# A ninth table picked by products, rows in a ring, and the layers' steps among the next duo's dots

**Trace summary.** How to read it: one execution, slowest core, us unless ns; L and a number is a source line. 1 busy time by engine, 2 the same in 40 slices (tenths; PEclk the granted TensorE clock), 3 DMA queues, 4 the chain that set the end, 5 groups by cost and what they waited for, 6 DMA issues and landing times.

```text
span 423.4 us, 7302 instructions
## 1 busy us (share of the span) xinstructions
PE 372.8 (88%) x2848; PEld 346.2 (82%) x2848; DVE 217.3 (51%) x361; ACT 170.2 (40%) x408; POOL 293.1 (69%) x295
## 2 busy tenths in 40 slices
PE   0548899999989999999999997999989997999447
PEld 0547799898979899988999897989989897989336
DVE  2759593915394364916393548526392548511011
ACT  1144275315622275316532472217613472327311
POOL 5778777777777777777777877777777877772000
PEclk9979699999998999999999999899999999999859
DMA  8999413496247924484258615691345615210220
GB/s 190 196 264 247 114 54 113 135 79 134 64 149 96 118 79 133 113 85 122 90 148 92 124 51 164 93 150 52 94 138 94 123 51 162 77 56 20 82 57 2
DMA packets 37391, 46.61 MB, mean 110 GB/s; under 512 B 19551, under 2 KB 29415, under 8 KB 37358
## 3 DMA queue, kind: packets, MB, share of 16 engines
q1 hardware_dynamic: 25891, 26.00, 33.6%
q0 software_dynamic: 9216, 18.89, 15.4%
q10 hardware_dynamic: 2251, 1.26, 1.1%
HBM read 37.27 MB, written 8.86 MB: 109 GB/s over the span
## 4 chain that ended last, share of the span: by engine, by line
PE 39%; POOL 31%; issue 10%; DMA 8%; DVE 7%; SPq 3%; ACTq 1%; ACT 1%
POOL rows L304 31%; PE dot_ps L351 12%; PE pick_ps L331 11%; PE tail_ps L376 6%; DVE onehot L440 5%; PE tail_ps L384 4%; DMA rows<-in_tbl,idx 3%; DMA rows<-in_tbl 3%; PE feat_ps L317 3%; PE tail_ps L370 2%; SPq L221 2%; DMA scratch<-dots 1%; DVE parts L465 1%; PE tail_ps L389 1%; ACTq L203 1%
## 5 line engine op out<-in xcount | busy, mean ns | idle before, releaser
L304 POOL DMA_INDIRECT rows<-in_tbl,idx x288 | 292.2, 1015 | 90.2 <-issue 85.1
L440 DVE TENSOR_TENSOR onehot<-ids_bc,row_int 125x512 fp32r<-125x512 int32 x256 | 161.8, 695 | 62.3 <-PE pick_ps L331 55.3
L331 PE MATMUL pick_ps<-onehot,parts 125*128 125x256 f32 x1024 | 143.6, 300 | 20.8 <-DVE parts L465 18.7
L331 PEld LDWEIGHTS pick_ps<-onehot,parts 125*128 125x128 f32 x1024 | 135.1, 205 | 24.2 <-issue 16.1
L351 PE MATMUL dot_ps<-feats 128*118 128x108 f32 x1024 | 122.2, 269 | 2.4 <-issue 1.5
L351 PEld LDWEIGHTS dot_ps<-feats 128*118 128x118 f32 x1024 | 112.7, 182 | 11.1 <-issue 6.8
L548 ACT COPY dots<-dot_ps 54x216 f32<-54x216 f32 x256 | 85.4, 333 | 39.0 <-PE dot_ps L351 32.2
L537 ACT COPY feats<-pick_ps 128x512 f32<-128x512 f32 x32 | 26.0, 812 | 89.8 <-PE pick_ps L331 89.8
L317 PE MATMUL feat_ps<-ident,rows 128*128 128x128 f32 x288 | 43.5, 274 | 12.3 <-DMA rows<-in_tbl,idx 12.3
L450 DVE TENSOR_SCALAR h<-tail_ps,bias 128x256 f32<-128x256 f32 x24 | 11.6, 484 | 69.9 <-PE tail_ps L376 47.0
L376 PE MATMUL tail_ps<-pairs_hi,w_hi 117*128 117x256 f32 x96 | 34.1, 355 | 12.5 <-DVE pairs_lo L459 12.5
(11 more groups left out here) (25 smaller groups left out, 104.4 us busy)
## 6 DMA issues: line engine op xcount, KB each, us to landing
ids_bc<-in_ids_t SPq DMA_DIRECT2D x32, 256.0 KB, 8.9
scratch<-dots SPq DMA_DIRECT2D x30, 182.2 KB
rows<-in_tbl,idx POOLq DMA_INDIRECT x288, 3.0
dots<-in_tbl SPq DMA_DIRECT2D x6, 448.0 KB
scratch<-dots SPq DMA_DIRECT2D x30, 87.8 KB
h<-scratch SPq DMA_DIRECT2D x90, 27.0 KB
dense_t<-in_dense SPq DMA_DIRECT2D x8, 128.0 KB
rows<-in_tbl SPq DMA_DIRECT2D x2, 448.0 KB
```

What stands on the lines that cost most here:

```text
L304: pool.indirect_dma_start(out=rows[:, i, slot, :], out_offset=None, in_=tables[f][:, :], in_offset=bass.IndirectOffsetOnAxis(ap=idx[:, t, ...
L331: mm = pe.matmul(pick_ps[:, s % 2, t * COLS:(t + 1) * COLS], parts[:, 2 * k + t, part, c, :], onehot[:, n % RING, t * COLS:(t + 1) * COLS] ...
L440: nc.vector.tensor_tensor(onehot[:, n % RING, :], ids_bc[0:PICK_K, k, :], row_int[0:PICK_K, c:c + 1].to_broadcast([PICK_K, 2 * COLS]), ALU ...
```

**Old kernel.**

| | before |
|---|---|
| median of 3 runs | 425.29 us |
| profiled execution, its own time | 425.56 us |
| its span in the profile | 423.4 us |
| PE busy | 372.8 us (88%), 2848 matmuls |
| POOL busy | 293.1 us (69%), and 85.1 us between its gathers without a wait that the profile shows |
| DVE busy | 217.3 us (51%) |
| ACT busy | 170.2 us (40%) |
| chain that ended last | PE 39%, POOL 31%, issue 10%, DMA 8%, DVE 7% |
| PE's longest waits | 18.7 us for `parts` (start), 12.5 us for `pairs_lo` (end), 12.3 us for gathered rows |

**Task.**

```python
e = jnp.stack([tbl_0[ids[:, 0]], ..., tbl_25[ids[:, 25]]], axis=1)   # 26 tables, 1000 to 125000 rows of 128 float32
combined = jnp.concatenate([dense[:, None, :], e], axis=1)           # 2048 x 27 x 128
inter = jnp.einsum('bfd,bgd->bfg', combined, combined)               # dots of all pairs, per sample
z = jnp.concatenate([dense, inter[:, IU0, IU1]], axis=1)             # 128 + 351
h = jnp.maximum(jnp.concatenate([z, dense], axis=1) @ W_top1 + b_top1, 0.0)   # 607 -> 512
h = jnp.maximum(h @ W_top2 + b_top2, 0.0)                            # 512 -> 256
y = h @ W_top3                                                       # 256 -> 1
```

**Patch.**

- A ninth table (23) is picked, in a fifth set of its own with one table, so that 17 tables are gathered (272 gathers).
- The picks take both tables of a set in turn for each one-hot matrix, where they took one table after the other.
- Gathered rows stand in a ring of 32 places, instead of three tiles' worth (54).
- The features of a sample have 28 places, one of them zero or unused, instead of 27: the dots' matmul has 112 columns instead of 108, on 120 instead of 118.
- The steps of the layers of duo u-1 run one by one among the dots of duo u; the last step runs after the first set of duo u+1. In the last duo the four steps of the first layer run among the dots of its first tile, and the other three steps of the duo before run right after its dots.
- The ten turns of a duo are spread: two among the dots of the duo before, one after each set, three among the dots of its first tile. ScalarE copies those among the picks, VectorE those among the dots. All results of the layers are copied by ScalarE.
- Turns and steps share three PSUM banks; the dots have three banks instead of two.
- At the start the one-hots are built by tensor_scalar with a float32 row number, four buffers stage the tables instead of five, and the ids' loads stand between the tables' loads.

```diff
-PICK_SETS = [(2, 5), (6, 10), (13, 14), (20, 22)]
+PICK_SETS = [(2, 5), (6, 10), (13, 14), (20, 22), (23,)]
...
-ROW_BUFS = 3
+ROWS = 32
 RING = 12
+ID_BUFS = 4
+MISC = 3
+DOT_BANKS = 3
+STAGES = 4
...
-PAIR_W = 2 * FEATS
+PAIR_W = 2 * SLOT
...
+EARLY = 2
+LATE = TURNS - EARLY - SETS
+
+def turns_after_set(u, k):
+    return [u * TURNS + r for r in (range(EARLY + 1) if u == 0 and k == 0 else [EARLY + k])]
+
+def turns_after_unit(u, i, n):
+    places = (1, 3, 5) if u < DUOS - 1 else (1, 5, 7)
+    if i == 0:
+        return [u * TURNS + EARLY + SETS + r for r in range(LATE) if places[r] == n]
+    return [(u + 1) * TURNS + r for r in range(EARLY) if (1, 5)[r] == n and u + 1 < DUOS]
+
+def steps_after_unit(u, i, n):
+    if u == 0:
+        return []
+    if u < DUOS - 1:
+        return [m for m in range(L3_STEP) if ((0, 4), (0, 6), (0, 7), (1, 2), (1, 4), (1, 7))[m] == (i, n)]
+    if i == 0:
+        return [m for m in range(L2_STEP) if (2, 3, 4, 6)[m] == n]
+    return list(range(L2_STEP, STEPS)) if n == UNITS - 1 else []
+
+def step_after_set(u, k):
+    return u >= 2 and k == 0
...
 # gpsimd
-                    if t >= ROW_BUFS:
-                        pool.wait_ge(feat_done, (t - ROW_BUFS) * BATCHES + b + 1)
...
+                        n = t * GATHERS + slot
+                        if n >= ROWS and (slot == b * TB or (n - ROWS) % GATHERS % TB == 0):
+                            before = n - ROWS
+                            pool.wait_ge(turn_done, before // GATHERS * BATCHES + before % GATHERS // TB + 1)
...
 # tensor
+            for u in range(DUOS):
+                for k in range(SETS):
+                    if u == 0:
+                        pe.wait_ge(low_cut, FIRST_OF_SET[k] + len(PICK_SETS[k]))
+                    pick_set(u * SETS + k)
+                    if step_after_set(u, k):
+                        layer_step(u - 2, L3_STEP)
+                    for n in turns_after_set(u, k):
+                        turn(n)
...
+                for i in range(2):
+                    tile_ready(2 * u + i)
+                    for x in range(UNITS):
+                        dot_unit(2 * u + i, x)
+                        for n in turns_after_unit(u, i, x):
+                            turn(n)
+                        for m in steps_after_unit(u, i, x):
+                            layer_step(u - 1, m)
+            for m in range(STEPS):
+                layer_step(DUOS - 1, m)
...
 # vector, one-hots
+                    if u == 0:
+                        nc.vector.tensor_scalar(to, src, row_of[0:PICK_K, c:c + 1], None, ALU.is_equal).then_inc(onehot_ready, 1)
...
 # scalar
+                for i in range(2):
+                    for x in range(UNITS):
+                        dots_out(2 * u + i, x)
+                        if u >= 1 and (i, x) == (0, 1):
+                            high_of_pairs(u - 1)
+                        for m in steps_after_unit(u, i, x):
+                            tail(u - 1, m)
                 if shared(u):
-                    act.wait_ge(dot_out, (u + 1) * 2 * BANKS)
+                    act.wait_ge(dot_out, (u + 1) * 2 * UNITS)
                     for lane in range(1, LANES, 2):
                         send_lane(act, u, lane)
```

More of the change, by code:

```diff
@@ L25 @@
 PICKS = len(PICKED)
+FIRST_OF_SET = [sum(len(s) for s in PICK_SETS[:k]) for k in range(SETS)]
 PICK_ROWS = 1000
@@ L31 @@
 GATHERS = len(GATHERED)
-ORDER = [0] + [f + 1 for f in GATHERED] + [f + 1 for f in PICKED]
+TB = 4
+BATCHES = -(-GATHERS // TB)
+SLOT = FEATS + 1
+DENSE_SLOT = 1
+TURN_SLOT = 4
+SET_SLOT = [2] + [SLOT - sum(len(s) for s in PICK_SETS[1:k + 1]) for k in range(1, SETS)]
+SLOT_TABLE = {SET_SLOT[k] + n: f for k, s in enumerate(PICK_SETS) for n, f in enumerate(s)}
+SLOT_TABLE.update({TURN_SLOT + g: f for g, f in enumerate(GATHERED)})
+ORDER = [0] + [SLOT_TABLE[x] + 1 for x in range(DENSE_SLOT + 1, SLOT)]
 TILES = BATCH // P
@@ L90, in sem @@
             return ctx.enter_context(nc.semaphore(name))
[L92 to L95, removed]
+        idx = sb("idx", [P, TILES, GATHERS], I32)
+        ids_bc = sb("ids_bc", [P, ID_BUFS, 2 * COLS], I32)
+        rows = sb("rows", [P, ROWS, DIM])
+        feats = sb("feats", [P, COLS // 2, HALF])
         dots = sb("dots", [P, PAIR_W, Q])
@@ L151, in build @@
         pick_out = sem("pick_out")
-        feat_done = sem("feat_done")
-        feat_out = [sem("feat_out_dve"), sem("feat_out_act")]
+        turn_done = sem("turn_done")
+        misc_free = [sem(f"misc_free{k}") for k in range(MISC)]
         dense_out = sem("dense_out")
@@ L161, in build, with sample_cols, turn_views @@
         tail_done = sem("tail_done")
[L162 to L171, removed]
+        y_out = sem("y_out")
+        def sample_cols(low, high, slot, wide):
+            cols = feats[:, low // 2:high // 2, 0:PAIR_W].rearrange("d y (l x) -> d y l x", l=2)
+            return cols[:, :, :, slot:slot + wide]
+        def turn_views(n):
+            t, low, wide = n // BATCHES % 2 * P, TURN_SLOT + n % BATCHES * TB, len(batch_slots(n % BATCHES))
+            return sample_cols(t, t + P, low, wide), misc_ps[TURN_JOB[n] % MISC][:, 0:wide * P].rearrange("d (f y l) -> d y l f", f=wide, l=2)
         def layer_views(u, m):
-            src = tail_ps[(u * STEPS + m) % 2][:, 0:COLS]
+            src = misc_ps[LAYER_JOB[u, m] % MISC][:, 0:COLS]
             if m < L2_STEP:
@@ L208, in _, with load_ids @@
         def _(sp):
[L209 to L212, removed]
+            def load_ids(s):
+                u, k = s // SETS, s % SETS
+                if s >= DUOS * SETS:
+                    return
+                if s >= ID_BUFS:
+                    sp.wait_ge(onehot_ready, (s - ID_BUFS + 1) * PICK_CHUNKS)
+                first, wide = FIRST_OF_SET[k], len(PICK_SETS[k])
+                sp.dma_start(ids_bc[:, s % ID_BUFS, 0:wide * COLS].rearrange("p (t s) -> p t s", t=wide),
+                             ids_t[first:first + wide, u * COLS:(u + 1) * COLS].rearrange("(o t) s -> o t s", o=1).to_broadcast([P, wide, COLS])
+                             ).then_inc(ids_in[s % ID_BUFS], 16)
             def load_dense(u):
@@ L242, in store @@
             def store(u):
-                sp.wait_ge(tail_out[(u * STEPS + L3_STEP) % 2], (u * STEPS + L3_STEP) // 2 + 1)
-                sp.dma_start(out[u * COLS:(u + 1) * COLS, :].rearrange("(o s) one -> o (s one)", o=1), y[:, u % 2, :]
-                             ).then_inc(y_out[u % 2], 16)
+                n = LAYER_JOB[u, L3_STEP]
+                sp.wait_ge(misc_free[n % MISC], n // MISC + 1)
+                sp.dma_start(out[u * COLS:(u + 1) * COLS, :].rearrange("(o s) one -> o (s one)", o=1), y[:, :]).then_inc(y_out, 16)
             sp.dma_start(idx[:, :, :], ids).then_inc(idx_in, 16)
[L248 to L253, removed]
+            for s in range(ID_BUFS):
+                load_ids(s)
+                for n in (2 * s, 2 * s + 1):
+                    load_table(n)
+            load_dense(0)
+            for n in range(2 * ID_BUFS, PICKS):
                 load_table(n)
[L255 to L258, removed]
+            load_dense(1)
+            sp.wait_ge(low_cut, PICKS - (PICKS - STAGES) % STAGES)
+            sp.wait_ge(w1_summed, 1)
             for c in range(PCHUNKS):
@@ L261, in _ @@
             sp.dma_start(w2[:, :, :], W2.rearrange("(c k) n -> k c n", k=P)).then_inc(w2_in, 16)
-            for k in range(SETS):
-                sp.wait_ge(onehot_ready, (k + 1) * PICK_CHUNKS)
-                load_ids(1, k)
+            for s in range(ID_BUFS, SETS + ID_BUFS):
+                load_ids(s)
             for u in range(DUOS):
-                if u + 1 < DUOS:
-                    if u >= 1:
-                        sp.wait_ge(tail_done, (u - 1) * STEPS + L2_STEP)
+                if 1 <= u < DUOS - 1:
+                    sp.wait_ge(tail_done, (u - 1) * STEPS + L2_STEP)
                     load_dense(u + 1)
+                send_dots(u)
+                for k in range(ID_BUFS, SETS):
+                    load_ids(SETS * (u + 1) + k)
                 if u >= 1:
                     store(u - 1)
-                send_dots(u)
                 take_pairs(u)
[L276 to L279, removed]
+                for k in range(ID_BUFS):
+                    load_ids(SETS * (u + 2) + k)
             store(DUOS - 1)
-            for k in range(2):
-                sp.wait_ge(y_out[k], 16 * (DUOS // 2))
+            sp.wait_ge(y_out, 16 * DUOS)
         @block.gpsimd
@@ L309, in _, with misc_bank @@
         @block.tensor
         def _(pe):
[L311 to L322, removed]
+            def misc_bank(j):
+                if j >= MISC:
+                    pe.wait_ge(misc_free[j % MISC], j // MISC)
+                return misc_ps[j % MISC]
@@ new lines, in emptied, with turn @@
+            def emptied(j):
+                pe.wait_ge(misc_free[j % MISC], j // MISC + 1)
+            def turn(n):
+                to, b = misc_bank(TURN_JOB[n]), n % BATCHES
```

(151 more changed lines are left out.)

261 lines of the change are left out of this document (113 added, 148 removed).

**Predicted.** TensorE was to set the duo's period, hardly moved at 46.9 to 47.5 us (1 to 4 us more in all); the start gains 6 us, gives back 4, and the end gains little: about 3 us less, 422 us, range 413 to 429.

**Outcome.** Run time went up by 1.9%.

The changed kernel takes 432.92 us (median of 4 runs, 431.01 to 435.09), the kernel before 425.05 us beside it (424.36 to 426.11). The ratio is 1.0187, with a 95% interval of 1.014 to 1.0233: slower by 7.9 us. The profiled execution took 431.01 us, with a span of 429.2 us.

The account below looks back on a forecast made before the run.

Parts of the forecast that it names:

- The start: Before the first duo's first dots: cheaper one-hots and earlier loads may bring 6 us.
- this give-back: Second duo: its 68th row lands near 95 us, TensorE asks near 91, so 4 us of the start's gain is lost.
- The period of a duo: Each duo: TensorE, not GpSimd, sets the period, 46.9 to 47.5 us, adding 1 to 4 us in all.
- The 45 us: TensorE's work in one duo of the kernel before, taken as some 45 us, to which the change's additions were added.
- The end: After the last dots: three layer steps, 4.7 us, fill the gap, but ScalarE's later send takes most of it back.
- The strongest way to a slower time: Steps among the dots make TensorE wait for pairs, a bank or ScalarE: one more microsecond per duo, about 430 us.

**Why the prediction was wrong.**

The forecast was 422 us, 3 us less than before; the measured time is 432.92 us, 7.9 us more. (A duo is two tiles of 128 samples; GpSimd gathers its rows, TensorE turns them four tables at a time, picks the rows of the other tables with VectorE's one-hots, and forms the dots, which become pairs for the layers.)

**The main cause: rows land 12 us after their gather in the second duo, not 3 us.** The prediction added 3 us to the time of issue, had the last row of the second duo in at 95 us and allowed 4 us for waiting. GpSimd kept its pace (66 gathers by 92.3 us, before 67), but the last row but one, its gather issued at 93.5 us, was in only 11.9 us later, at 105.4 us; from the first duo's dots to the third's 8.8 us were lost, with the added picks and the layers that moved out allowed for. The loads of ids for the next duo were issued at 88 to 93 us and the DMA engines were 82% busy from 94 to 106 us. With those loads left out, and all engines' instructions kept, the same gather landed in 3.05 us and the kernel took 421.8 us, 11.1 us less. That this is the forecast's 422 is chance: there the start was still slower and the period shorter than forecast. The Trainium skill says in "DMA: Bandwidth & Descriptors", section "Issuing engines are not separate DMA queues", that DMAs started by ScalarE, SyncE and GpSimd run on the same 16 engines and interleave; the two landing times agree with that.

**Why the change made this matter.** The kernel before has four of these five loads of ids for each duo, and its DMA engines are 86% busy from 86 to 104 us. But there TensorE spends 86.5 to 97.3 us on the first duo's layers, the loads were issued at 83 to 85 us and the engines' share is down to 0.21 by 102 us, and the turns of the second duo run at 100 to 105 us without a wait worth naming. The change puts the layers behind those turns, so that they ask for rows from 95 us on. TensorE stood for 3.2 and 3.6 us there and for 2.7 us in the first duo. Behind each of the two waits in the second duo the granted clock was 0.50 for about 3 us (99 to 102 and 106 to 109 us), the lower of its two levels, 1.2 GHz, where the kernel before had 1.00 from 100 to 107 us; eight matmuls of the dots took 1.59 instead of 0.83 us. With the first duo's layers put back ahead of the second duo's dots, the kernel took 4.2 us more than the one before instead of 7.9 (430.2 us, median of ten runs from 423.8 to 433.1). In its profile the waits in the second duo are gone, and in their place the third duo waits 7.5 us for a gather that took 13.7 us to land: the order explains a part of the loss, and how large a part is left open. Whether the kernel before would gain as well without the ids' loads was not tried, so the 11.1 us are what they cost the changed kernel, not a cost that is new.

**The start: 6 us forecast, none come.** The prediction had the first dots 6 us earlier, from cheaper one-hots and earlier loads. It took 53.5 us for their beginning, which is a later piece of them; they began at 51.6 us. After the change they came 1.6 us later, at 53.2 us. The one-hots were cheaper: eight took 3.40 instead of 4.99 us, and the second set's tables were cut at 22.6 instead of 28.3 us. But the change puts a third turn after the first set, which waited 5.4 us for rows, and loads the fifth set's ids behind the weights, so that their one-hots came 4.1 us late. Both can be read in the code and were passed over. Neither decides the time: with both mended the first dots began at 47.5 us and the kernel took 432.22 us, because TensorE then waited 8.2 and 9.4 us for rows. The prediction had this give-back in kind and sized it at 4 us; it is all of the gain.

**The period of a duo: 46.9 to 47.5 us forecast, 45.8 measured.** That TensorE, not GpSimd, would set it was right: the turns wait for no rows after 106 us. What was mis-sized is its work before. The 45 us held lost time: in the later duos four sets of 32 picks took 4.5 to 5.6 us instead of 4.1, and the 64 dots took 7.4 us with two banks. The two sets of 5.6 us stand right behind waits for rows, and the granted clock was 0.50 (1.2 GHz) in each for about 3 us, from 126 to 129 and from 266 to 269 us:

```profile
264.75 0.66 PE L317 MATMUL feat_ps<-ident,rows 128*128 128x128 f32 x4 [2.42 <-DMA rows<-in_tbl,idx]
265.16 5.56 PE L331 MATMUL pick_ps<-onehot,parts 125*128 125x256 f32 x32
```

The other two, of 5.1 and 4.5 us, ran at 1.00, and there the loads of weights waited for VectorE's one-hots. After the change every such set takes 4.1 to 4.2 us and the granted clock is 1.00 from 128 to 380 us: with the waits for rows their lower clock went too, which the prediction had not counted. The banks are worth 0.2 us of the period by the run with two. That the one-hots are in time because each matrix is freed within its own products, and not only at the second table, was argued and not tested. Over the five duos from the third's dots to the eighth's this term was forecast at 1 to 4 us more and came out at 4.4 us less, so it hid 5 to 8 us of the miss.

**The end: right in kind, with one cost that did not come.** Three steps of the seventh duo's layers, 4.7 us, fill the gap after the last dots. The prediction took most of it back, because ScalarE sends its lanes only behind those steps. It did send them 3.9 us later after the end of the dots (4.7 us, before 0.8), but from the end of the dots to the first pairs it was 12.2 us, before 12.0. With SyncE's lanes already out, ScalarE's took 1.9 us to issue instead of 3.9, and the last was in 3.3 us after its issue instead of 5.6. From the eighth duo's dots to the end TensorE does 10.8 us more and the stretch is 6.8 us longer, so 4.0 of the 4.7 us were gained.

**The strongest way to a slower time** was named in the prediction as steps among the dots that make TensorE wait for pairs, a bank or ScalarE, at 430 us. The time came out near that, but none of these waits is there: after 106 us the dots wait 0.5 us in a duo for ScalarE's last copy, once 0.9 us for a bank in the last duo, and else TensorE waits only for the last duo's pairs.

**What to carry to other kernels.**

A transfer's landing time is not a constant: for each wait near the start, before a producer has built up a lead, look at what else is in the DMA queues at that moment, and take the landing time of a busy stretch, not the median. Independent work that stands ahead of a wait hides it; before such work is moved behind the wait, ask what will fill the time, above all in the first passes. And when an earlier start moves the end by nothing, look for the first thing that still happens at the same time in every version: here the turn of the second duo's rows, at 105 to 108 us whether the first dots began at 47 or at 55 us.

**What the runs showed of the hardware.**

- A gather of 128 rows (64 KB) landed 3.05 us after its issue with the DMA engines 19% busy, and 11.9 to 14.2 us after it in a stretch with loads of ids under way (in the changed kernel and three variants with another start, issued at 90.8 to 94.3 us). GpSimd's pace of issue did not change with it (14 to 15 gathers in 18 us, with the engines 19% or 69% busy).
- In the kernel before, TensorE stood 2.4 us for rows and then ran at a granted clock of 0.50 (1.2 GHz) from 266 to 269 us: 32 picks took 5.56 us. Behind another wait of 2.4 us, at 360 us, the clock stayed at 1.00 and 32 picks took 4.08 us. So the price of a wait can be more than the wait, and is not the same each time.
- VectorE compared 125x512 int32 ids with a row number in 0.43 us (eight in 3.40 us) as tensor_scalar with a float32 scalar, and in 0.62 us (eight in 4.99 us) as tensor_tensor with a broadcast operand. The Trainium skill gives tensor_scalar on float32 in SBUF twice the rate of tensor_tensor ("VectorE: DVE Perf Modes", section "The perf-mode tier table (the rule you actually need)"); the ratio here, with int32 read, is 1.47.
